# Quantised FFN weights: transposes moved out of the attention windows into a pass of their own at the head of the gate stage, by way of a DRAM scratch

## The chip, the cores and the metric

The kernel runs as one program on the 8 cores of one Trainium2 chip. Each core has a matmul engine (PE, its weight loads shown as PEld), a vector engine (DVE), a scalar engine (ACT), GpSimd (POOL) and a sync engine (SP), with DMAs issued here by SP, ACT and POOL. The cores do not talk to each other: each takes half of one batch's sequence. The metric is device time in microseconds of the slowest core, lower is better.

## The reference

Per token of x (4 x 4096 x 1024, float32): a layer norm, then `x + attention(xn) + ffn(xn)`. The attention is a chunked delta rule with short convolutions, two FIR filters (3 and 63 taps), a gate that mixes four branches, an RMS norm and an output projection. The change touches the weights of the FFN, which are quantised block by block before use:

```python
def fp4_quant_dequant(x):                  # blocks of 16 along the last dim
    scale = max(abs(xb)) / 6.0 ; scale = maximum(scale, 1e-12)
    idx = searchsorted(_MID, abs(xb / scale))
    q = _GRID[idx] * sign(xb) * scale
gate = fp4_linear(x, w_gate)               # w_gate, w_up: 2816 x 1024
y = fp4_linear(x, w_up)
return fp4_linear(silu(gate) * y, w_down)  # w_down: 1024 x 2816
```

## The kernel before

All operands are float32. The program is five stages with a barrier of all engines between them (`P.barrier()`, L338, L601, L1113, L1439, L1567):

- Stage 2 (L340 to L601): layer norm, projections q, k, v, their convolutions, into DRAM.
- Stage 3 (L608 to L1113): 16 windows of 256 tokens of the delta rule, one after the other. A window's work goes to and fro between PE and DVE through PSUM.
- Stage 4 (L1120 to L1439): FIR filters on DVE, the gate, the mix, the output projection, 8 tiles of 256 tokens. Its head (L1158 to L1194) loads w1, wo and w2 (SP queue), then ACT, DVE and PE compute a temperature and a floor in turn, and the loads of the first tile wait for that.
- Stage 5 (L1441 to L1625): the FFN. It reads the quantised and transposed weights from the DRAM buffers wgT_s, wuT_s and wdT_s.

Those buffers are made in stage 3. `p5a_jobs` (L707 to L714) lists 136 jobs, each a 128 x 512 piece of a weight: 44 of w_gate, 44 of w_up, 48 of w_down, of which 8 are 128 x 256. Each window calls `p5a_slot` (L725) three times at each of three places: behind the scaling of k and v (L866), behind the triangular solve (L987) and at the window's end, behind `win_free` (L1108). One such set of three calls is called a group here; 136 jobs are 45 groups and one job more, so 46 groups in all.

In the text of the program a slot does this, in this order:

1. For the job that was quantised one slot back or more (job k-2 in slot k): PE waits for its quantisation and for ACT's copies of the job before, and transposes it, 4 times 128 x 128, into the PSUM bank psA5 (L740, L736). ACT waits for the transposes and for all DMAs that ACT has issued so far, copies 4 times from psA5 to uqaA or uqaB (L746) and issues 4 stores of 64 KB to the target (helper `st`, L271).
2. ACT issues the load of job k into wqbA, wqbB or wqbC (helper `ld`, L268).
3. DVE waits for that load and quantises the tile in place, 20 instructions (L686 to L704).

So with three tiles the load of a job is issued while DVE still quantises the one before.

One rule of the helper class decides much of what follows. Each queue has one DMA semaphore, and a wait on it is never a wait for one transfer:

```python
    def wait(self, eng, tok):
        name, val = tok
        if name.endswith("_d"):
            val = self.cnt[name]
            self.fence_pending[name] = max(self.fence_pending.get(name, 0), val)
```

`val` is the count of everything that this queue has been given up to this line of the program, and the queue's next DMA waits for the same count too (`Prog.ins`).

After the last window, L1110 and L1111 drain the jobs that are still open.

Of the kernel before, what the change touches and what calls it, by code (L numbers as in the profile page):

```python
# [188 lines left out]
def build_nc(upto="ALL", dbg=(), skip=(), p3stop=99):  # L189
    nc = bass.Bass("TRN2", target_bir_lowering=False)  # L190
    es = contextlib.ExitStack()
    P = Prog(nc, es)

    def dram(name, shape, kind="Internal"):
        k = "ExternalOutput" if (name in dbg and kind == "Internal") else kind
        return nc.dram_tensor(name, shape, F32, kind=k).ap()

    IN = {}
# [194 lines left out]
    for pp in range(NPP):  # L393
        own = pp >= 4
        for s in range(4):
# [213 lines left out]
    sb3 = lambda name, p, f, dt=F32: es3.enter_context(nc.sbuf_tensor(name, [p, f], dt))  # L609
    ps3 = lambda name, p, f: es3.enter_context(nc.psum_tensor(name, [p, f], F32))  # L610
# [60 lines left out]
    P.waits("sync", [tpre])  # L671

    nwin_run = 1 if upto == "P3w1" else NWIN
    wqbd = [sb3("wqbA", 128, 512), sb3("wqbB", 128, 512), sb3("wqbC", 128, 512)]
    uqad = [sb3("uqaA", 128, 512), sb3("uqaB", 128, 512)]
    gqa = sb3("gqa", 128, 512)
    sga = sb3("sga", 128, 512)
    qra = sb3("qra", 128, 32)
    rca = sb3("rca", 128, 32)
    psA5 = ps3("psA5", 128, 512)  # L680

    def emit_quant_a(buf, K):
# [36 lines left out]
    t_ld = {}
    t_q = {}  # L720
    t_tr = {}
    t_ev = {}
    t_sp = {}

    def p5a_slot(drain=False):  # L725
        if p5c["tr"] < p5c["q"] - (0 if drain else 1):
            n = p5c["tr"]
            (wname, wtgt, rc, c0, K) = p5a_jobs[n]
            P.wait("tensor", t_q[n])
            P.wait("tensor", t_ev.get(n - 1))  # L730
            sname = "p5at%d" % (n % 2)
            for kc in range(K // 128):
                last = kc == K // 128 - 1
                if last:
                    P.cnt[sname] += 1
                    P.ins("tensor", lambda E, kc=kc, n=n, sname=sname: E.transpose(  # L736
                        psA5[:, kc * 128:(kc + 1) * 128],
                        wqbd[n % 3][:, kc * 128:(kc + 1) * 128], ident[:]).then_inc(P.sem[sname], 1))
                else:
                    TT(lambda E, kc=kc, n=n: E.transpose(psA5[:, kc * 128:(kc + 1) * 128],  # L740
                                                         wqbd[n % 3][:, kc * 128:(kc + 1) * 128], ident[:]))
            t_tr[n] = (sname, P.cnt[sname])
            P.wait("scalar", t_tr[n])
            P.wait("scalar", t_sp.get(n - 2))
            for kc in range(K // 128):
                P.ins("scalar", lambda E, kc=kc, n=n: E.copy(  # L746
                    uqad[n % 2][:, kc * 128:(kc + 1) * 128], psA5[:, kc * 128:(kc + 1) * 128]),
                    inc=(kc == K // 128 - 1))
            t_ev[n] = ("scalar_t", P.cnt["scalar_t"])
            for kc in range(K // 128):  # L750
                t_sp[n] = st(wtgt[c0 // 128 + kc][:, rc * 128:(rc + 1) * 128],
                             uqad[n % 2][:, kc * 128:(kc + 1) * 128], eng="scalar")
            p5c["tr"] = n + 1
        if p5c["ld"] < NJOB and p5c["ld"] - p5c["tr"] < 3:
            m = p5c["ld"]
            (wname, wtgt, rc, c0, K) = p5a_jobs[m]
            t_ld[m] = ld(wqbd[m % 3][:, 0:K], IN[wname][rc * 128:(rc + 1) * 128, c0:c0 + K], eng="scalar")
            p5c["ld"] = m + 1
        if p5c["q"] < p5c["ld"]:
            p = p5c["q"]  # L760
            (wname, wtgt, rc, c0, K) = p5a_jobs[p]
            P.wait("vector", t_ld[p])
            t_q[p] = emit_quant_a(wqbd[p % 3][:, 0:K], K)
            p5c["q"] = p + 1

    rot_banks = [psB0, psB1, psW0]
# [16 lines left out]
    for wi in range(nwin_run):  # L783
        own = wi >= NWIN // 2
        p4 = wi // 2
        off = (wi % 2) * 256
# [86 lines left out]
        for h in range(H):  # L873
            for c in range(8):
# [8 lines left out]
                for c2 in range(2):  # L883
# [6 lines left out]
                       inc=(h == H - 1 and c == 7 and c2 == 1))  # L890
# [15 lines left out]
        for lvl in range(4):  # L906
            last = (lvl == 3)
            for cc in range(4):
                for (h, c) in tiles_by_cc[cc]:
# [9 lines left out]
                       inc=(cc == 3 and (h, c) == tiles_by_cc[cc][-1]))  # L919
# [7 lines left out]
            for cc in range(4):  # L927
                for (h, c) in tiles_by_cc[cc]:
# [6 lines left out]
                    else:  # L935
# [6 lines left out]
                       inc=(cc == 3 and (h, c) == tiles_by_cc[cc][-1]))  # L942
# [178 lines left out]
    sb4 = lambda name, p, f, dt=F32: es4.enter_context(nc.sbuf_tensor(name, [p, f], dt))  # L1121
# [20 lines left out]
    statc = sb4("statc", 128, 64)  # L1142
    stF = sb4("stF", 64, 128)
    hmid2 = [sb4("hmidA", 128, 128), sb4("hmidB", 128, 128)]
    tmpP = sb4("tmpP", 128, 256)
    p4rot = {"g": 0, "ev": {}}
    p4banks_ref = []
    ptile = sb4("ptile", 128, 16)
    otm = sb4("otm", 128, 1024)
    onF = sb4("onF", 128, 8 * 128)  # L1150
# [4 lines left out]
    psQ0 = ps4("psQ0", 128, 512)  # L1155
# [40 lines left out]
    for ti in range(8):  # L1196
        T0 = ti * 256
        tl4 = []
        for ci in range(8):
            lo = T0 - 62  # L1200
            for (seg0, seg1) in ((lo, T0), (T0, T0 + 256)):
                dst0 = seg0 - lo
                t = seg0
                while t < seg1:
                    if t < 0:
                        src_row = 3 * 8 + ci
                        col = 512 + t
# [38 lines left out]
        for s in range(2):  # L1246
# [5 lines left out]
            for j0 in range(0, len(jobs), 4):  # L1252
# [34 lines left out]
            for tix in range(4):  # L1287
                c0 = tix * 16
# [8 lines left out]
            for tix in range(4):  # L1297
                c0 = tix * 16
# [205 lines left out]
    for g in range(NST + 2):  # L1504
        if g < NST:
            n0, nsz, m = stages[g]
# [34 lines left out]
        if g >= 2:  # L1541
# [51 lines left out]
    for mg in range(4):  # L1593
# [15 lines left out]
        for mm_ in range(4):  # L1609
            m = mg * 4 + mm_  # L1610
# [32 lines left out]
```

How the kernel before makes its waits and increments, by code:

```python
    def ins(self, eng, fn, inc=False, dma=False):  # L43
        tok = None
        if dma:
            name = eng + "_d"
            pend = self.fence_pending.get(name, 0)
            if pend > self.fenced.get(name, 0):
                self.q[eng].append(lambda E, name=name, v=pend: E.wait_ge(self.sem[name], v))
                self.fenced[name] = pend
            self.cnt[name] += 16
            tok = (name, self.cnt[name])
            def wrapped(E, fn=fn, name=name):
                fn(E).then_inc(self.sem[name], 16)
# [5 lines left out]
                def wrapped(E, fn=fn, name=name):  # L60
                    fn(E)
                    E.drain().then_inc(self.sem[name], 1)
# [13 lines left out]
    def wait(self, eng, tok):  # L76
        if tok is None:
            return
        name, val = tok
        if name.endswith("_d"):
            val = self.cnt[name]
            self.fence_pending[name] = max(self.fence_pending.get(name, 0), val)
        self.q[eng].append(lambda E, name=name, val=val: E.wait_ge(self.sem[name], val))
# [1 line left out]
    def waits(self, eng, toks):  # L85
        best = {}
        for t in toks:
            if t is None:
                continue
            n, v = t
            if n.endswith("_d"):
                v = self.cnt[n]
                self.fence_pending[n] = max(self.fence_pending.get(n, 0), v)
            best[n] = max(best.get(n, 0), v)
        for n, v in best.items():
            self.q[eng].append(lambda E, n=n, v=v: E.wait_ge(self.sem[n], v))
```

## Time and profile before

| | us |
|---|---|
| two timed runs | 17,484.5 and 17,606.0, median 17,545.3 |
| the profiled execution, its own time | 17,447.8 |
| its span on the slowest core (core 5) | 17,446.3 |
| spans of the 8 cores | 17,272.2 to 17,446.3 |
| busy on that core: PE, DVE, ACT | 8,393.3, 7,990.6, 984.4 |
| stage 3, first slot to last DVE work | some 3,307 to 9,667 |
| head of stage 4 | 9,671 to 9,728 |

A busy time is a sum over the whole span; it does not say which engine a stage waits for. A row of the timeline gives start, duration, engine, line, operation, and in brackets how long the engine stood idle before it and what ended the idle time. Rows with ACTq, SPq or POOLq are the issuing of a DMA, not its transfer.

### The profile page before, as it was taken

What the parts mean: (1) busy time and instruction counts of PE and PEld (TensorE: products, weight loads), DVE (VectorE), ACT (ScalarE), POOL (GpSimd) and SP (SyncE); (2) the same over time, 40 slices, a digit from 0 to 9 for tenths busy, and PEclk for the clock granted to TensorE, in tenths of its full rate; (3) what the DMA queues carried; (4) which work ended last, traced back from release to release, by engine and by line L of the source; (5) the groups of instructions that cost most, each with busy time, mean ns of one, the idle gap of its engine ahead of it and who ended that gap; (6) DMA issues with size and microseconds to landing.
All of it is one profiled execution on the core that took longest, in us unless ns stands there. A gap on an engine that the chain in (4) does not pass through costs nothing.

```text
span 17446.3 us, 137048 instructions; the slowest of 8 cores (17272.2 to 17446.3 us)
## 1 busy us (share of the span) xinstructions
PE 8393.3 (48%) x42878; PEld 4900.4 (28%) x42878; DVE 7990.6 (46%) x15867; ACT 984.4 (6%) x3169; POOL 553.5 (3%) x1036
## 2 busy tenths in 40 slices
PE   4555454555544555555556132113212317997665
PEld 1222121333333333333334022112101213444222
DVE  3344555443444444434443645664665464766000
ACT  1111111000000000000000000000000000000000
POOL 0000000000000000000000000000000000111111
PEclk8777676655555555555555566556656657988776
DMA  1000000000000000000000100000000001011001
GB/s 52 18 23 26 27 28 23 24 16 16 24 18 20 17 19 21 21 20 23 21 20 17 39 13 6 9 11 13 6 9 11 13 6 49 27 34 49 27 27 33
DMA packets 269947, 382.57 MB, mean 22 GB/s; under 512 B 58374, under 2 KB 188358, under 8 KB 268138
## 3 DMA queue, kind: packets, MB, share of 16 engines
q1 hardware_dynamic: 122922, 166.01, 3.0%
q0 software_dynamic: 48384, 130.16, 2.2%
q10 hardware_dynamic: 97920, 77.64, 1.4%
q8 instruction: 349, 5.72, 0.1%
q14 instruction: 372, 3.05, 0.1%
HBM read 232.01 MB, written 141.62 MB: 21 GB/s over the span
## 4 chain that ended last, share of the span: by engine, by line
PE 41%; DVE 38%; issue 7%; DMA 5%; DVEq 3%; ACT 2%; SPq 1%; ACTq 1%; POOL 1%; POOLq 0%
DVE lng L1238 11%; PE psB L535 5%; PE psF L1600 3%; PE psW L1050 2%; PE psF L1518 2%; PE psF L1522 2%; DVE gqa L701 2%; DVEq L69 2%; PE psB L974 2%; PE psB L1320 2%; PE psB L1600 2%; DVE gqa L698 2%; PE psQ L1423 2%; SPq L268 1%; DVE upb L1063 1%
## 5 line engine op out<-in xcount | busy, mean ns | idle before, releaser
L1238 DVE SCALAR_TENSOR_TENSOR lng<-vwin,firw_l,lng 128x256 f32<-128x256 f32 x3968 | 1920.6, 484 | 307.5 <-issue 13.3
L1265 PE MATMUL psB<-identt,shrt 128*128 128x128 f32 x63 | 14.4, 355 | 1563.6 <-DVEq L103 1563.6
L1614 DVE TENSOR_TENSOR y<-y,psB 128x512 f32<-128x512 f32 x8 | 5.5, 688 | 1288.4 <-DMA y<-y_s 975.5
L1050 PE MATMUL psW<-upb,PTt 128*32 128x256 f32 (+3 forms) x896 | 418.3, 565 | 338.9 <-DVEq L62 338.9
L913 PE MATMUL psW<-Lp,Up 32*32 32x32 f32 x4096 | 405.4, 237 | 364.3 <-DVEq L62 364.3
L1600 PE MATMUL psB<-wdr,hqk 128*128 128x512 f32 x352 | 308.1, 1028 | 543.2 <-DMA hqk<-hqT_s 383.4
L1063 DVE SCALAR_TENSOR_TENSOR upb<-psW,lamcol,upb 32x256 f32<-32x256 f32 x448 | 215.9, 482 | 727.3 <-PE psW L1057 434.3
L535 PE MATMUL psB<-xnT,wk_t 128*128 128x512 f32 x1024 | 516.5, 668 | 60.6 <-DVEq L62 44.9
L1600 PE MATMUL psF<-wdr,hqk 128*128 128x512 f32 x1056 | 542.9, 669 | 0.0
L1518 PE MATMUL psF<-wgk,xq 128*128 128x512 f32 (+1 forms) x1024 | 462.0, 610 | 56.1 <-DMA wuk<-wuT_s 40.3
L913 PEld LDWEIGHTS psW<-Lp,Up 32*32 32x32 f32 x4096 | 384.4, 150 | 370.7 <-issue 370.7
L535 PE MATMUL psB<-xnT,wv_t 128*128 128x512 f32 x1024 | 466.1, 616 | 28.1 <-DVEq L62 28.1
L1265 PE MATMUL psQ<-identt,shrt 128*128 128x128 f32 x33 | 7.4, 345 | 939.6 <-DVEq L103 939.6
L1522 PE MATMUL psF<-wuk,xq 128*128 128x512 f32 (+1 forms) x1024 | 455.5, 603 | 0.0
L938 PE MATMUL psW<-Dst,i32t 32*32 32x32 f32 x4096 | 405.4, 237 | 98.9 <-DVEq L62 98.9
L1265 PEld LDWEIGHTS psB<-identt,shrt 128*128 128x128 f32 x63 | 9.8, 184 | 1571.7 <-issue 1571.7
L938 PEld LDWEIGHTS psW<-Dst,i32t 32*32 32x32 f32 x4096 | 384.3, 150 | 105.6 <-issue 105.6
L740 PE MATMUL psA<-identt,wqbA 128*128 128x128 f32 x122 | 36.8, 431 | 773.9 <-DVEq L62 772.5
L916 PE MATMUL psW<-Up,Lp 32*32 32x32 f32 x4096 | 405.9, 236 | 0.0
L940 PE MATMUL psW<-Dst,Lp 32*32 32x32 f32 x4096 | 405.9, 236 | 0.0
L467 PE MATMUL psT<-identt,xn_tm 128*128 128x128 f32 x192 | 55.1, 425 | 705.3 <-DVEq L62 705.3
L940 PEld LDWEIGHTS psW<-Dst,Lp 32*32 32x32 f32 x4096 | 386.3, 152 | 0.0
(431 smaller groups left out, 16745.8 us busy)
## 6 DMA issues: line engine op xcount, KB each, us to landing
hqk<-hqT_s POOLq DMA_DIRECT2D x352, 64.0 KB, 2.2
x_tm<-x SPq DMA_DIRECT2D x32, 512.0 KB
khat_s<-kbuf POOLq DMA_DIRECT2D x64, 256.0 KB, 2.7
v_s<-vbuf POOLq DMA_DIRECT2D x64, 256.0 KB, 2.3
kw<-khat_s SPq DMA_DIRECT2D x128, 128.0 KB
vw<-v_s SPq DMA_DIRECT2D x128, 128.0 KB
hqT_s<-hqbA POOLq DMA_DIRECT2D x176, 64.0 KB, 1.9
hqT_s<-hqbB POOLq DMA_DIRECT2D x176, 64.0 KB, 2.0
```

The lines of the kernel that those rows point to most:

```text
L69: E.drain()
L535: TT(lambda E, wt=wt, ki=ki, mi=mi, pb=pb: E.matmul(psP[pb][:], wt[:, ki * 1024 + mi * 128: ki * 1024 + (mi + 1) * 128], xnT[:, ki * 512:( ...
L913: TT(lambda E, L_t=L_t, U_t=U_t, rb=rb, cb=cb: E.matmul(psW2[rb:rb + 32, cb:cb + 32], U_t, L_t, start=True, stop=True, tile_position=(rb, ...
L916: TT(lambda E, L_t=L_t, U_t=U_t, rb=rb, cb=cb: E.matmul(psW2[rb:rb + 32, 256 + cb:256 + cb + 32], L_t, U_t, start=True, stop=True, tile_po ...
L938: TT(lambda E, i_t=i_t, D_t=D_t, outap=outap, tp=tp: E.matmul(outap, i_t, D_t, start=True, stop=False, tile_position=tp))
L940: TT(lambda E, L_t=L_t, D_t=D_t, outap=outap, tp=tp: E.matmul(outap, L_t, D_t, start=False, stop=True, tile_position=tp), inc=(cc == 3 and ...
L1050: TT(lambda E, h=h, j=j, nk=nk: E.matmul(psW1[32 * (j % 4):32 * (j % 4) + 32, 0:256], PTt[0:nk, 0 * 256 + j * 32: 0 * 256 + j * 32 + 32], ...
L1063: V(lambda E, h=h, j=j: E.scalar_tensor_tensor(upb[32 * (j % 4):32 * (j % 4) + 32, (h * 2 + j // 4) * 256 + 0:(h * 2 + j // 4) * 256 + 256 ...
L1238: V(lambda E, ci=ci, base=base, j=j: E.scalar_tensor_tensor(lng[:, ci * 256:(ci + 1) * 256], vwin[:, base + j: base + 256 + j], firw_l[:, ...
L1518: TT(lambda E, m=m, kc=kc, nsz=nsz, a5=a5: E.matmul(psF[a5][:, 0:nsz], xq5[:, kc * 2048 + m * 128: kc * 2048 + (m + 1) * 128], wgk[:, kc * ...
L1522: TT(lambda E, m=m, kc=kc, nsz=nsz, b5=b5: E.matmul(psF[b5][:, 0:nsz], xq5[:, kc * 2048 + m * 128: kc * 2048 + (m + 1) * 128], wuk[:, kc * ...
L1600: TT(lambda E, mm_=mm_, nn=nn, kc=kc, pb=pb: E.matmul(psF[mm_ * 2 + nn][:, 0:512], hqk[pb][:, mm_ * 128:(mm_ + 1) * 128], wdr[:, kc * 1024 ...
```

## The change

Stage 3 no longer transposes weights. A slot now stores the quantised tile as it is (one DMA, 128 x 512) into a DRAM scratch, qsp_s, and loads the next one; there are two tiles instead of three, and a load waits for the store out of its tile. PSUM bank psA5 and the tiles uqaA, uqaB and wqbC are gone. At the head of stage 4, between the issue of that stage's weight loads and the first wait for them, a new loop of ACT and PE reads the scratch back in 264 pieces (256 of which there are two to each full job, and one to each of the 8 short ones), transposes each piece, copies it out of PSUM and stores it to the old targets. It uses the banks psQ0, psB0 and psB1 in turn, which the rest of stage 4 uses after it. An unused tile and an unused list are dropped.

```diff
+    qsp_s = dram("qsp_s", [136, 128, 512])
-    wqbd = [sb3("wqbA", 128, 512), sb3("wqbB", 128, 512), sb3("wqbC", 128, 512)]
-    uqad = [sb3("uqaA", 128, 512), sb3("uqaB", 128, 512)]
+    wqbd = [sb3("wqbA", 128, 512), sb3("wqbB", 128, 512)]
-    psA5 = ps3("psA5", 128, 512)
     def p5a_slot(drain=False):
-        if p5c["tr"] < p5c["q"] - (0 if drain else 1):
+        if p5c["tr"] < p5c["q"]:
             n = p5c["tr"]
             (wname, wtgt, rc, c0, K) = p5a_jobs[n]
-            P.wait("tensor", t_q[n])
-            P.wait("tensor", t_ev.get(n - 1))
...
-            P.wait("scalar", t_tr[n])
-            P.wait("scalar", t_sp.get(n - 2))
-            for kc in range(K // 128):
-                P.ins("scalar", lambda E, kc=kc, n=n: E.copy(
-                    uqad[n % 2][:, kc * 128:(kc + 1) * 128], psA5[:, kc * 128:(kc + 1) * 128]),
-                    inc=(kc == K // 128 - 1))
-            t_ev[n] = ("scalar_t", P.cnt["scalar_t"])
-            for kc in range(K // 128):
-                t_sp[n] = st(wtgt[c0 // 128 + kc][:, rc * 128:(rc + 1) * 128],
-                             uqad[n % 2][:, kc * 128:(kc + 1) * 128], eng="scalar")
+            P.wait("scalar", t_q[n])
+            t_sp[n] = st(qsp_s[n][:, 0:K], wqbd[n % 2][:, 0:K], eng="scalar")
             p5c["tr"] = n + 1
-        if p5c["ld"] < NJOB and p5c["ld"] - p5c["tr"] < 3:
+        if p5c["ld"] < NJOB and p5c["ld"] - p5c["tr"] < 2:
             m = p5c["ld"]
             (wname, wtgt, rc, c0, K) = p5a_jobs[m]
-            t_ld[m] = ld(wqbd[m % 3][:, 0:K], IN[wname][rc * 128:(rc + 1) * 128, c0:c0 + K], eng="scalar")
+            P.wait("scalar", t_sp.get(m - 2))
+            t_ld[m] = ld(wqbd[m % 2][:, 0:K], IN[wname][rc * 128:(rc + 1) * 128, c0:c0 + K], eng="scalar")
...
     t4l.append(ld(misc[0:1, 0:16], IN["floorp"]))
+    rb5 = [sb4("rb5A", 128, 256), sb4("rb5B", 128, 256)]
+    uqr = [sb4("uqrA", 128, 256), sb4("uqrB", 128, 256)]
...
+    for n in range(NSUB + 2):
+        if n >= 2:
+            j = n - 2
+            (ji, wtgt, rc, sc0, off, Ks) = p5a_subs[j]
+            bank = [psQ0, psB0, psB1][j % 3]
+            P.wait("tensor", evt.get(j - 3))
+            P.wait("tensor", rlt[j])
...
+            trt[j] = (sname, P.cnt[sname])
+            P.wait("scalar", trt[j])
+            P.wait("scalar", ("scalar_d", P.cnt["scalar_d"]))
+            for kc in range(Ks // 128):
+                P.ins("scalar", lambda E, kc=kc, j=j, bank=bank: E.copy(
+                    uqr[j % 2][:, kc * 128:(kc + 1) * 128], bank[:, kc * 128:(kc + 1) * 128]),
+                      inc=(kc == Ks // 128 - 1))
+            evt[j] = ("scalar_t", P.cnt["scalar_t"])
+            for kc in range(Ks // 128):
+                st(wtgt[sc0 // 128 + kc][:, rc * 128:(rc + 1) * 128],
+                   uqr[j % 2][:, kc * 128:(kc + 1) * 128], eng="scalar")
+        if n < NSUB:
+            (ji, wtgt, rc, sc0, off, Ks) = p5a_subs[n]
+            P.wait("scalar", trt.get(n - 2))
+            rlt[n] = ld(rb5[n % 2][:, 0:Ks], qsp_s[ji][:, off:off + Ks], eng="scalar")
     P.waits("scalar", t4l)
     P.waits("vector", t4l)
     P.waits("tensor", t4l)
```

The lines above `...` in the new loop are the PE transposes, two to a piece. In the rows below, line numbers of the kernel after are its own.

ACT's own order in a group of stage 3, before. psA is the bank psA5, uqa the tile of the transposed piece, wqb that of the loaded weight.

```order
L746 COPY uqaB<-psA 128x128 [waits p5at1,scalar_d]
L746 COPY uqaB<-psA 128x128 x3
L271 DMA wgT_s<-uqaB 128x128 [waits scalar_d]
L271 DMA wgT_s<-uqaB 128x128 x3
L268 DMA wqbA<-wg 128x512
L746 COPY uqaA<-psA 128x128 [waits p5at0,scalar_d]
```

The load behind the stores waits for nothing. The same place after:

```order
L272 DMA qsp_s<-wqbA 128x512 [waits vector_t,scalar_d]
L269 DMA wqbB<-wg 128x512 [waits scalar_d]
L272 DMA qsp_s<-wqbB 128x512 [waits vector_t,scalar_d]
L269 DMA wqbA<-wg 128x512 [waits scalar_d]
L272 DMA qsp_s<-wqbA 128x512 [waits vector_t,scalar_d]
L269 DMA wqbB<-wg 128x512 [waits scalar_d]
```

Each store now waits for DVE's quantisation (vector_t), and each load waits for ACT's DMA count, in which that store is the latest. The copies and the four small stores have left the place.

PE at the group in the middle of a window, before:

```order
L974 MATMUL psB<-DfinPad,kbT 128x32 x7
L740 MATMUL psA<-identt,wqbB 128x128 [waits vector_t,scalar_t]
L740 MATMUL psA<-identt,wqbB 128x128 x2
L736 MATMUL psA<-identt,wqbB 128x128
L740 MATMUL psA<-identt,wqbC 128x128 [waits vector_t,scalar_t]
...
L740 MATMUL psA<-identt,wqbA 128x128 [waits vector_t,scalar_t]
L740 MATMUL psA<-identt,wqbA 128x128 x2
L736 MATMUL psA<-identt,wqbA 128x128
L992 MATMUL psW<-S_t,wf 128x256 [waits vector_t]
```

These transposes are gone from stage 3. ACT at the head of stage 4 after, where the Exp of the temperature was the first instruction before:

```order
L269 DMA rb5A<-qsp_s 128x256 [waits scalar_d,sync_t,vector_t,scalar_t,tensor_t,gpsimd_t]
L269 DMA rb5B<-qsp_s 128x256
L1182 COPY uqrA<-psQ 128x128 [waits p5at0,scalar_d]
L1182 COPY uqrA<-psQ 128x128
L272 DMA wgT_s<-uqrA 128x128 [waits scalar_d]
L272 DMA wgT_s<-uqrA 128x128
L269 DMA rb5A<-qsp_s 128x256 [waits p5at0]
L1182 COPY uqrB<-psB 128x128 [waits p5at1,scalar_d]
...
L272 DMA wdT_s<-uqrB 128x128
L1200 ACTIVATE tmp<-tmp 4x1 [waits sync_d]
```

ACT issues the next load behind the stores, and the next copies wait for all of them. L1200, the Exp, stands behind the whole loop. PE in the same loop:

```order
L1176 MATMUL psQ<-identt,rb5B 128x128 [waits scalar_t,scalar_d]
L1172 MATMUL psQ<-identt,rb5B 128x128
L1176 MATMUL psB<-identt,rb5A 128x128 [waits scalar_t,scalar_d]
L1172 MATMUL psB<-identt,rb5A 128x128
```

Each pair waits for ACT's DMA count as it stands at that line of the program.

## Rows read from the trace of the kernel before

**Rows 1.** The page: shares of the chain that ended last, by engine.

```profile
PE 41%; DVE 38%; issue 7%; DMA 5%; DVEq 3%; ACT 2%; SPq 1%; ACTq 1%; POOL 1%; POOLq 0%
```

**Rows 2.** Stage 3 as one stretch: us, busy PE, PEld, DVE, ACT, POOL, PEclk, DMA share, GB/s.

```profile
3300.00:9671.00 6371.00, 3372.70 (x28316) 2355.88 (x28314) 2591.24 (x5175) 212.56 (x1033) 34.54 (x64) 0.54 0.06 19
```

**Rows 3.** Timeline of DVE, group at a window's end.

```profile
7198.42 0.35 DVE L1101 TENSOR_SCALAR S_t<-S_t,lamcol 128x256 f32<-128x256 f32 x1
7208.51 0.69 DVE L686 TENSOR_REDUCE qra<-wqbA 128x32 f32<-128x512 f32 x1 [9.74 <-DMA wqbA<-wu]
...
7221.47 0.69 DVE L686 TENSOR_REDUCE qra<-wqbB 128x32 f32<-128x512 f32 x1 [0.28 <-issue]
```

**Rows 4.** Waits before L686: us, times, over all of stage 3.

```profile
  DMA wqbA<-wu: 119.8, 15
  DMA wqbA<-wd: 119.1, 16
  DMA wqbA<-wg: 112.9, 14
```

**Rows 5.** The page: PE's transposes of weight tiles, one of three groups.

```profile
L740 PE MATMUL psA<-identt,wqbA 128*128 128x128 f32 x122 | 36.8, 431 | 773.9 <-DVEq L62 772.5
```

**Rows 6.** Timeline of SP: the first load of the next window.

```profile
7199.01 0.32 SPq L268 DMA_DIRECT2D kw<-khat_s  x1
```

**Rows 7.** DMA issues: line, count, KB each, median us to landing.

```profile
v_s<-vbuf POOLq DMA_DIRECT2D x64, 256.0 KB, 2.3
...
y_s<-otm ACTq DMA_DIRECT2D x16, 512.0 KB, 2.6
```

**Rows 8.** Timelines of ACT and DVE: a window's first group.

```profile
7269.55 0.43 ACT L844 COPY vT<-psW 128x128 f32<-128x128 f32 x2
...
7287.06 0.45 ACTq L268 DMA_DIRECT2D wqbA<-wd  x1
...
7290.05 0.69 DVE L686 TENSOR_REDUCE qra<-wqbA 128x32 f32<-128x512 f32 x1 [7.37 <-DMA wqbA<-wd]
```

**Rows 9.** The stretch in which SP loads the next window.

```profile
7199.00:7214.00 15.00, 2.17 (x8) 1.43 (x8) 4.71 (x10) 1.55 (x8) 0.00 (x0) 0.50 0.89 277
```

**Rows 10.** Timeline of ACT: a load of 256 KB, one of 128 KB, a two-piece copy.

```profile
7203.11 0.47 ACTq L268 DMA_DIRECT2D wqbA<-wu  x1
7208.40 0.77 ACT L746 COPY uqaA<-psA 128x128 f32<-128x128 f32 x4 [7.24 <-DMA wqbA<-wu]
...
7432.85 0.45 ACTq L268 DMA_DIRECT2D wqbA<-wd  x1
7435.16 0.78 ACT L746 COPY uqaA<-psA 128x128 f32<-128x128 f32 x4 [4.25 <-DMA wqbA<-wd]
...
7445.28 0.43 ACT L746 COPY uqaB<-psA 128x128 f32<-128x128 f32 x2 [9.34 <-PE psA L736]
7445.85 0.92 ACTq L271 DMA_DIRECT2D wdT_s<-uqaB  x2
7446.80 0.45 ACTq L268 DMA_DIRECT2D wqbC<-wd  x1
```

**Rows 11.** Timeline of all engines, end of stage 3 and head of stage 4.

```profile
9666.89 0.35 DVE L1101 TENSOR_SCALAR S_t<-S_t,lamcol 128x256 f32<-128x256 f32 x1
9667.64 0.18 PEld L740 LDWEIGHTS psA<-identt,wqbA 128*128 128x128 f32 x1 [2.15 <-issue]
...
9668.47 0.43 ACT L746 COPY uqaB<-psA 128x128 f32<-128x128 f32 x2 [263.35 <-PE psA L736]
...
9671.38 5.99 SPq L268 DMA_DIRECT2D w_t<-w  x9
...
9720.48 1.28 ACT L1174 ACT_TABLE_LOAD   x1 [51.58 <-DMA misct<-floorp]
```

**Rows 12.** Timeline of ACT: the latest-landing of the eight 128 KB loads.

```profile
9401.04 0.45 ACTq L268 DMA_DIRECT2D wqbA<-wd  x1
9404.35 0.77 ACT L746 COPY uqaA<-psA 128x128 f32<-128x128 f32 x4 [5.25 <-DMA wqbA<-wd]
```

More of the change, by code:

```diff
@@ L725, in p5a_slot @@
     def p5a_slot(drain=False):
-        if p5c["tr"] < p5c["q"] - (0 if drain else 1):
+        if p5c["tr"] < p5c["q"]:
             n = p5c["tr"]
             (wname, wtgt, rc, c0, K) = p5a_jobs[n]
-            P.wait("tensor", t_q[n])
-            P.wait("tensor", t_ev.get(n - 1))
-            sname = "p5at%d" % (n % 2)
-            for kc in range(K // 128):
[L733 to L742, printed above, removed]
-            P.wait("scalar", t_tr[n])
-            P.wait("scalar", t_sp.get(n - 2))
-            for kc in range(K // 128):
-                P.ins("scalar", lambda E, kc=kc, n=n: E.copy(
-                    uqad[n % 2][:, kc * 128:(kc + 1) * 128], psA5[:, kc * 128:(kc + 1) * 128]),
-                    inc=(kc == K // 128 - 1))
-            t_ev[n] = ("scalar_t", P.cnt["scalar_t"])
-            for kc in range(K // 128):
-                t_sp[n] = st(wtgt[c0 // 128 + kc][:, rc * 128:(rc + 1) * 128],
-                             uqad[n % 2][:, kc * 128:(kc + 1) * 128], eng="scalar")
+            P.wait("scalar", t_q[n])
+            t_sp[n] = st(qsp_s[n][:, 0:K], wqbd[n % 2][:, 0:K], eng="scalar")
             p5c["tr"] = n + 1
-        if p5c["ld"] < NJOB and p5c["ld"] - p5c["tr"] < 3:
+        if p5c["ld"] < NJOB and p5c["ld"] - p5c["tr"] < 2:
             m = p5c["ld"]
             (wname, wtgt, rc, c0, K) = p5a_jobs[m]
-            t_ld[m] = ld(wqbd[m % 3][:, 0:K], IN[wname][rc * 128:(rc + 1) * 128, c0:c0 + K], eng="scalar")
+            P.wait("scalar", t_sp.get(m - 2))
+            t_ld[m] = ld(wqbd[m % 2][:, 0:K], IN[wname][rc * 128:(rc + 1) * 128, c0:c0 + K], eng="scalar")
             p5c["ld"] = m + 1
@@ L762, in p5a_slot @@
             P.wait("vector", t_ld[p])
-            t_q[p] = emit_quant_a(wqbd[p % 3][:, 0:K], K)
+            t_q[p] = emit_quant_a(wqbd[p % 2][:, 0:K], K)
             p5c["q"] = p + 1
@@ L1144, in build_nc @@
     hmid2 = [sb4("hmidA", 128, 128), sb4("hmidB", 128, 128)]
-    tmpP = sb4("tmpP", 128, 256)
     p4rot = {"g": 0, "ev": {}}
-    p4banks_ref = []
     ptile = sb4("ptile", 128, 16)
@@ L1170, in build_nc @@
     t4l.append(ld(misc[0:1, 0:16], IN["floorp"]))
+    rb5 = [sb4("rb5A", 128, 256), sb4("rb5B", 128, 256)]
+    uqr = [sb4("uqrA", 128, 256), sb4("uqrB", 128, 256)]
+    p5a_subs = []
+    for (ji, (wname, wtgt, rc, c0, K)) in enumerate(p5a_jobs):
+        off = 0
+        while off < K:
+            Ks = min(256, K - off)
+            p5a_subs.append((ji, wtgt, rc, c0 + off, off, Ks))
+            off += Ks
+    NSUB = len(p5a_subs)
+    rlt = {}
+    trt = {}
+    evt = {}
+    for n in range(NSUB + 2):
[5 more added lines that the diff above has]
+            P.wait("tensor", rlt[j])
+            sname = "p5at%d" % (j % 2)
+            for kc in range(Ks // 128):
+                if kc == Ks // 128 - 1:
+                    P.cnt[sname] += 1
+                    P.ins("tensor", lambda E, kc=kc, j=j, bank=bank, sname=sname: E.transpose(
+                        bank[:, kc * 128:(kc + 1) * 128], rb5[j % 2][:, kc * 128:(kc + 1) * 128],
+                        ident[:]).then_inc(P.sem[sname], 1))
+                else:
+                    TT(lambda E, kc=kc, j=j, bank=bank: E.transpose(
+                        bank[:, kc * 128:(kc + 1) * 128], rb5[j % 2][:, kc * 128:(kc + 1) * 128], ident[:]))
+            trt[j] = (sname, P.cnt[sname])
[6 more added lines that the diff above has]
+            evt[j] = ("scalar_t", P.cnt["scalar_t"])
+            for kc in range(Ks // 128):
+                st(wtgt[sc0 // 128 + kc][:, rc * 128:(rc + 1) * 128],
[4 more added lines that the diff above has]
+            rlt[n] = ld(rb5[n % 2][:, 0:Ks], qsp_s[ji][:, off:off + Ks], eng="scalar")
+    p4rot["ev"][-3] = evt[NSUB - 3]
+    p4rot["ev"][-2] = evt[NSUB - 2]
+    p4rot["ev"][-1] = evt[NSUB - 1]
     P.waits("scalar", t4l)
```

## The prediction

> **What bounds the kernel now.** I read the chain that ended last first. It gives PE 41% and DVE 38% of the span [rows 1], so no single engine is the bound. In stage 3 (6,371 us) PE is busy 3,373 and DVE 2,591 [rows 2]: together not quite the stretch, and mostly in turn. So the question is what DVE and PE wait for around the weight jobs. The timeline of DVE at a window's end shows it. The window's last scaling ends at 7198.77, the first quantisation of the group starts at 7208.51 after 9.74 us of idling for the load of its tile, and the second starts 0.28 us after the first [rows 3]. That is the pattern of all groups: the first load is late, because in the program it stands behind this group's first transposes and copies; the two others land under a running quantisation. Over stage 3 the late first loads cost DVE 119.8 + 119.1 + 112.9 = 351.8 us in 45 waits [rows 4], 7.8 us each. This is on the path: all that PE does next needs DVE.
>
> There is a row that invites a wrong reading: PE idles 773.9 us ahead of its weight transposes of one tile, nearly all of it for DVE [rows 5]. Taking the transposes out of stage 3 doesn't give that back. PE waits there for the scalings or the quantisation that DVE is still busy with, and the next thing that PE does waits for the same DVE.
>
> **Stage 3, what goes.** DVE's 20 instructions per job stay. PE's 528 transposes and ACT's 528 copies move, but they lay under DVE's quantisations, so I count nothing for them. What does go is the late first load. In the new order ACT stores job k-1 and then loads job k as soon as DVE has finished job k-1, so for the groups in the middle and at the end of a window this happens some 100 us ahead. For a window's first group both stand behind ACT's copies of k and v, which end at 7269.98, and DVE's scalings then last to 7290.05 - 7.37 = 7282.68 [rows 8], 12.7 us for two transfers of under 3. All 45 waits shrink to an ordinary gap of about 0.25: 45 x (7.82 - 0.25) = 341 us less.
>
> **Stage 3, what comes.** Inside a group the store of job k-1 now waits for DVE, the load of job k waits for that store to land, and DVE waits for the load. Behind the waiting store on ACT stand only that load, the next pair and the next window's copies, which nobody needs sooner. DVE itself is stopped twice in each full group: 136 jobs less 46 first ones are 90 stops. One stop is made of:
> - DVE's end to a DMA issue on another queue, 0.25: 7198.77 to 7199.01 on SP [rows 3, 6].
> - The 256 KB store. Before has none from ACT's queue. 256 KB from POOL land in 2.3, 512 KB from ACT in 2.6 [rows 7]. With the wake-up of the waiting engine I take 2.6; the ends are 2.3 and 2.9.
> - The 256 KB load, issue to first use by DVE: 7287.06 to 7290.05, 2.99 [rows 8]. It could be 2.7 or, where SP is loading a window, 5.3 [rows 10].
> - Less the 0.28 that stands there today [rows 3].
>
> That is 5.56 a stop, and 90 x 5.56 = 500 us. At a window's end the first stop now comes at about 7212, 13 us behind 7199, where SP's loads still fill the DMA engines (share 0.89 up to 7214) [rows 9]; I add 1 us in 15 groups, 15 us. The ends for a stop are 5.0 and 6.5, so 450 to 585 us in all. It can't be below nothing: the order puts the two transfers one behind the other, between two instructions of DVE.
>
> The Trainium skill (DMA: Bandwidth & Descriptors, Anatomy of one DMA) states a fit of about 2.0 us plus the bytes at 436 GB/s for one DMA, most of it completion and not transfer. It is fitted for GpSimd's path. By it 256 KB would take 2.6, both ways; the load's row here says 2.99 with the wake-up, so by the page a stop would be some 0.3 shorter and the sum some 27 us less. The measured row decides. The page's advice to batch transfers speaks against the 264 small loads below.
>
> At the stage's end the last job's transposes, copies and stores keep the barrier from 9667.24, where DVE is done, to 9671.38 [rows 11]. The new last store lies far ahead of it: 3.5 us less. **Stage 3 in sum: -341 + 500 + 15 - 3.5 = +171 us.**
>
> **The new loop.** 128 full jobs give two pieces, 8 short ones one: 264. Its tiles are in pairs and its banks in threes, so it looks pipelined. It isn't: every wait on ACT's DMA count is for all that ACT has issued, so the transposes of piece j also wait for the load of piece j+1, which ACT issued as its last act of the round before. Each round is one closed chain:
> - Issue of a 128 KB load to the next engine's start, 2.31: 7432.85 to 7435.16 [rows 10]. Of the eight such loads five took 2.28 to 2.32, two beside SP's loads 4.2 and 4.4, and one, alone, 3.31 [rows 12]. The stores issued just before it land sooner.
> - Two transposes with ACT's wake-up, 0.83: 9667.64 to 9668.47 [rows 11].
> - Two copies up to the first store's issue, 0.57, then two store issues up to the load's issue, 0.95: 7445.28, 7445.85, 7446.80 [rows 10].
>
> That is 4.66 a round, and 264 x 4.66 = 1,230 us. SP's weight loads fill the DMA engines for the first 49 us or so; there a load takes 5.29 in place of 2.9 (7203.11 to 7208.40) [rows 10], so 7 rounds cost 2.4 more, 17 us. The first two loads add 5. What the loop covers: ACT sat from 9671.4 to 9720.5 waiting for the weights [rows 11], 49 us. Nothing else lies beside it. DVE's first instruction of stage 4 waits for ACT's Exp, which is now behind the loop, and the first FIR tile waits for the token after that; DVE's long FIR work is there to cover the loop and is not let at it. **The loop in sum: 1,230 + 17 + 5 - 49 = +1,203 us.** The ends: 4.4 a round if a wake-up is quicker than read, 5.7 if loads land like the slowest of the eight, 3.31 [rows 12]: 1,135 to 1,480 us.
>
> **Sum.** 171 + 1,203 = +1,374. On the profiled execution's own 17,447.8 this makes 18,822. The timed runs' median, 17,545, is 97 above it; the same step on it is 18,919. I forecast 18,900, 8% slower. About 2% (351 us) is what a measurement of this kernel can tell from no change.
>
> **Rivals.**
> A, not slower: the waits cost nothing, so that the change doesn't stop anyone. The place is the loop. If the loads ran ahead, a round would cost ACT's own work, 0.57 + 0.95 + 0.45 = 2.0, and 264 rounds 528 us; if the stores and loads in stage 3 were hidden too, the sum is 528 + 22 - 49 - 341 - 3.5 = +157, so 17,700, no change. It decides from a round of 2.7 us downwards; real gain needs under 1.5, less than ACT's own work. For it: three banks, two tiles, a long queue. Against it: the printed waits, and the fact that ACT's copies in the trace already start only when the load before has landed [rows 10].
> B, slower landings. All 8 cores now run many small DMAs at the same moment, in lockstep, on shared DRAM. For it: one of eight loads took 3.31 [rows 12]. Against: a core moves 256 KB in 4.7 us, 55 GB/s, and it moved 277 while windows load [rows 9]. At 3.31 a round is 5.66, 264 us more: 19,170. The same page (Latency and other measured facts) has DRAM latency rise from 0.2 us to 2 us under high load, which would be more still; no run here shows it.
> C, the PE clock. In stage 3 PE has a mean granted clock of 0.54 [rows 2], so it runs at 1.2 GHz but for 8% of the time, some 510 us, at 2.4 GHz. PE now stands still some 11 us longer in each group. If that took all of the fast share away, the work in it would double: 510 x 3,373/6,371 = 270 us more, 19,170. Against it: PE has next to nothing to do through each group's three quantisations of 13 us (7208.51 to 7221.47 for one) [rows 3], and yet got that share. By the Trainium skill (TensorE: Matmul & The Clock Gate, Part 1) the array starts at the half clock and falls back to it after idling; by that rule too nothing changes where it has long fallen back. In the loop the clock is taken as low already.
>
> **How the numbers follow.** The forecast's case has 0.79, with its own ends at 18,700 (rounds of 4.4, stops of 5.0, and the profiled execution's level) and 19,100. B has 0.11, C 0.06, A 0.04, of which 0.01 is for a real gain. The range is 18,680 to 19,250: the low end of the sum, and B with somewhat long stops. Faster by over 2%: 0.01; within 2%: 0.03; slower: 0.96.
>
> **What would show it.** Right: a stretch of about 1,250 us at stage 4's head in which DVE does nothing, PE and ACT are busy under a fifth each, and ACT's load issues are 4.6 to 4.8 us apart; the wait before the first quantisation of a group gone, and 90 waits of 5 to 6 us before the others, each ended by the load; stage 4's tiles and stage 5 as long as now. Wrong: rounds near 2 us (A), near 5.7 (B); a stage 3 longer by over 300 us with a clock below 0.54 (C); or stops in stage 3 well under 5 us.

## The result and the profile after

The kernel after takes 18,910 us (median of 11 runs, 18,724 to 19,057), the kernel before 17,530 (median of 10). The ratio is 1.0771, with a 95% interval of 1.0718 to 1.0823. Some executions of any kernel are slower, with a lower granted clock on one die or both, and every ratio here is made from the others alone. The forecast was 18,900 in a range of 18,680 to 19,250.

The chain that ended last, by engine, from the page of after (its span is 18,827.2 us, on core 0):

```profile
PE 39%; DVE 35%; DMA 10%; issue 7%; DVEq 3%; ACTq 2%; ACT 2%; SPq 1%; POOL 1%; POOLq 0%
```

Against [rows 1] one share has grown by much: DMA, from 5% to 10%. The DMA engines are not busy for it (a mean of 24 GB/s over the span, 21 before). The chain now goes through the landing of single transfers.

The waits of DVE ahead of the first instruction of a quantisation (L685, answers to [rows 4]): what ended them, us, times.

```profile
  DMA wqbA<-wd: 89.5, 16
  DMA wqbB<-wd: 86.9, 16
  DMA wqbA<-wu: 79.2, 15
  DMA wqbB<-wg: 74.7, 15
  DMA wqbB<-wu: 73.2, 14
  DMA wqbA<-wg: 71.9, 14
  issue: 15.0, 46
```

Before, 45 waits for the first load of a group made 351.8 us, and the other 91 gaps were ordinary ones:

```profile
  issue: 26.0, 91
```

Now 90 waits make 475.4 us, 5.28 each, and all 46 firsts are ordinary gaps, 0.33 us each.

One group of after at a window's end, DVE and ACT (answers to [rows 3]):

```profile
5241.42 0.35 DVE L1079 TENSOR_SCALAR S_t<-S_t,lamcol 128x256 f32<-128x256 f32 x1
5242.15 0.69 DVE L685 TENSOR_REDUCE qra<-wqbA 128x32 f32<-128x512 f32 x1 [0.37 <-issue]
...
5254.13 0.69 DVE L703 TENSOR_TENSOR wqbA<-gqa,qra 128x512 f32<-128x512 f32 x1
5259.80 0.69 DVE L685 TENSOR_REDUCE qra<-wqbB 128x32 f32<-128x512 f32 x1 [4.98 <-DMA wqbB<-wg]
```

```profile
5254.98 0.33 ACTq L272 DMA_DIRECT2D qsp_s<-wqbA  x1
5257.15 0.34 ACTq L269 DMA_DIRECT2D wqbB<-wg  x1
```

The first quantisation starts at once, where it waited 9.74 us before. Then DVE ends at 5254.82, the store is issued 0.16 later, the load 2.17 after that, and DVE has its tile 2.65 after that: 4.98 us of standing still. This stop is a little shorter than the mean of 5.28.

One round of the new loop, all engines:

```profile
10505.45 0.40 ACTq L269 DMA_DIRECT2D rb5A<-qsp_s  x1
10507.67 0.18 PEld L1176 LDWEIGHTS psB<-identt,rb5B 128*128 128x128 f32 x1 [4.24 <-issue]
10507.70 0.45 PE L1176 MATMUL psB<-identt,rb5B 128*128 128x128 f32 x1 [3.87 <-DMA rb5A<-qsp_s]
...
10508.50 0.43 ACT L1182 COPY uqrB<-psB 128x128 f32<-128x128 f32 x2 [4.09 <-PE psB L1172]
10509.08 0.81 ACTq L272 DMA_DIRECT2D wuT_s<-uqrB  x2
10509.98 0.40 ACTq L269 DMA_DIRECT2D rb5B<-qsp_s  x1
```

Look at the third line: PE transposes the piece in rb5B, and what it waited for is the load of rb5A, the next piece. That is the shared count at work. This round is 10505.45 to 10509.98, 4.53 us. The mean is higher: from the copies of the fifth piece (9859.25) to those of the last (11059.02) 259 rounds pass, 4.63 us each.

The steady part of the loop as one stretch (columns as in [rows 2]), and the wait of DVE for the whole of it:

```profile
9860.00:11060.00 1200.00, 171.16 (x518) 74.89 (x518) 0.00 (x0) 112.88 (x518) 0.00 (x0) 0.50 0.20 57
```

```profile
DVE tmp L1202 <- ACTq L62: 1255.2, 1, 1255.2
```

PE is busy for a seventh, ACT for a tenth, DVE not at all, and the DMA engines for a fifth. No engine is the bound. The order is.

Worked out from the first and last starts of the lines on each core, medians of 8 cores, in us:

| | before | after | difference | forecast |
|---|---|---|---|---|
| stage 3, first scaling of k to last scaling of S | 6,343 | 6,456 | +112 | +171, of it -3.5 behind this span's end |
| from there to the Exp at stage 4's head | 52 | 1,251 | +1,199 | +1,203 |
| Exp to the last output addition of stage 4 | 4,768 | 4,798 | +30 | 0 |

The two places that the change touches make +1,311. The timed difference is 1,351 by the ratio and 1,381 by the two medians. The rest lies in stages whose code is the same: by the same medians over cores stage 3 starts 34 us later, stage 4 takes the 30 of the table, and the gate stage of the FFN 59 more (the last section has more on that).

### The profile page after: what moved, and what is told of

Its sections match the earlier page's. It is cut to its first block, busy times and chain, and to the rows that moved or that the text cites. A ratio compares the mean times of both kernels' runs of the same rounds, so it can differ in the third digit from the quotient of the medians.

```text
span 18827.2 us, 139020 instructions; the slowest of 8 cores (18663.4 to 18827.2 us)
## 1 busy us (share of the span) xinstructions
PE 8477.8 (45%) x42878; PEld 4898.3 (26%) x42878; DVE 7990.1 (42%) x15867; ACT 996.0 (5%) x3169; POOL 553.5 (3%) x1036
## 4 chain that ended last, share of the span: by engine, by line
PE 39%; DVE 35%; DMA 10%; issue 7%; DVEq 3%; ACTq 2%; ACT 2%; SPq 1%; POOL 1%; POOLq 0%
DVE lng L1264 10%; PE psB L536 4%; PE psF L1626 3%; PE psF L1544 2%; PE psW L1028 2%; PE psF L1548 2%; DVE gqa L700 2%; DVEq L69 2%; PE psB L952 2%; PE psB L1346 2%; PE psB L1626 2%; DMA rb5A<-qsp_s 2%; DMA rb5B<-qsp_s 2%; DVE gqa L697 1%; PE psQ L1449 1%
## 5 line engine op out<-in xcount | busy, mean ns | idle before, releaser
L894 PEld LDWEIGHTS psW<-Up,Lp 32*32 32x32 f32 x4096 | 386.2, 152 | 0.0
```

Source lines behind the costliest of these rows:

```text
L894: TT(lambda E, L_t=L_t, U_t=U_t, rb=rb, cb=cb: E.matmul(psW2[rb:rb + 32, 256 + cb:256 + cb + 32], L_t, U_t, start=True, stop=True, tile_po ...
```

## The experiments

A ratio is always against the kernel before, timed on the same chip beside it. In e2 and e4 to e10 a helper issues DMAs on semaphores of their own:

```diff
+    def dma_own(dst, src, name, eng="scalar"):
+        P.cnt[name] += 16
+        P.q[eng].append(lambda E, d=dst, s=src, name=name: E.dma_start(out=d, in_=s).then_inc(P.sem[name], 16))
+        P.seq += 1
+        return (name, P.cnt[name])
```

### e1: the loop twice

```diff
+    p5a_subs = p5a_subs + p5a_subs
     NSUB = len(p5a_subs)
```

> The kernel after with the list of pieces doubled, so that the loop at the head of stage 4 makes every piece twice; the second pass writes the same values again. Theory (each round is one closed chain of a load's landing, two transposes, two copies and three DMA issues, beside nothing): the second pass costs 264 x 4.54 us = 1,199 us, the round read from the profile after, so some 20,110 us and 1.145 to 1.15 of before. Rival (the cost is a one-off, from weight loads and a cold start of the stage): under 600 us more.

Measured: 20,076 us, 1.1455 (1.1373 to 1.1537). DVE's wait for the loop on core 0:

```profile
DVE tmp L1203 <- ACTq L62: 2469.5, 1, 2469.5
```

1,214 us more than with one pass, 4.6 a round. The loop's cost is its rounds, not an opening cost: the second pass has no weight loads beside it and is no cheaper.

### e2: each tile its own semaphore in the loop

```diff
-            P.wait("scalar", ("scalar_d", P.cnt["scalar_d"]))
+            P.wait("scalar", ust.get(j - 2))
...
-            rlt[n] = ld(rb5[n % 2][:, 0:Ks], qsp_s[ji][:, off:off + Ks], eng="scalar")
+            rlt[n] = dma_own(rb5[n % 2][:, 0:Ks], qsp_s[ji][:, off:off + Ks], "rl%d" % (n % 2))
```

> The kernel after with one semaphore for each of the loop's two load tiles and two store tiles, so that the transposes of a piece wait for its own load alone and the load of the next piece may be in the air meanwhile; tiles, banks, transfers and instructions are the same. Theory (the shared count closes the chain): two loads in flight make the round half of 2.3 + 0.8 + 0.6 + 0.9 = 4.6 us, so 2.3; the loop falls from 1,249 to some 640 us, the kernel to 18,300 and 1.044. Rival (the transfers as such are the bound: small pieces, 8 cores on shared DRAM at once): the round stays at 4.5 and the ratio at 1.077.

Measured: 18,271 us, 1.0444 (1.0375 to 1.0513); from stage 3's end to the Exp 653 us in place of 1,251. Its timeline, ACT and PE:

```profile
10102.72 0.39 ACTq L276 DMA_DIRECT2D rb5A<-qsp_s  x1
10102.98 0.18 PEld L1183 LDWEIGHTS psQ<-identt,rb5B 128*128 128x128 f32 x1 [2.31 <-issue]
10103.01 0.45 PE L1183 MATMUL psQ<-identt,rb5B 128*128 128x128 f32 x1 [1.94 <-DMA rb5B<-qsp_s]
...
10105.24 0.18 PEld L1183 LDWEIGHTS psB<-identt,rb5A 128*128 128x128 f32 x1 [1.97 <-issue]
```

PE now starts on rb5B right behind the issue of rb5A's load, and waits for rb5B's own load. Transfers, tiles and instructions are those of after; only what is waited for has changed, and half of the loop is gone. The bytes and the size of the pieces were not the bound. (The stores have semaphores of their own too, so the run does not say how much of it is the load's wait and how much the stores'.)

### e7: four tiles

```diff
-    rb5 = [sb4("rb5A", 128, 256), sb4("rb5B", 128, 256)]
-    uqr = [sb4("uqrA", 128, 256), sb4("uqrB", 128, 256)]
+    rb5 = [dtm[:, _i * 256:(_i + 1) * 256] for _i in range(4)]
+    uqr = [stm4[:, _i * 256:(_i + 1) * 256] for _i in range(4)]
...
-    for n in range(NSUB + 2):
+    for n in range(NSUB + 4):
```

> As e2, with four load tiles and four store tiles (laid on tiles that stage 4 uses later). Theory (with two tiles a round is half of the chain, 2.3 us; with four, ACT's own queue is the bound: two copies up to the first store 0.57, two stores and a load to issue 1.3): 1.9 us a round, the loop some 100 us shorter than in e2, 18,170 and 1.038. Rival (DMA completions of small pieces come no faster than one piece in 2.3 us): as e2, 1.044.

Measured: 18,249 us, 1.0287 (1.0180 to 1.0394), loop and head 564 us. The timed interval holds the expected 1.038 at its edge; the stretch in the trace is the sharper evidence, 89 us under e2's where some 100 were expected. ACT in it:

```profile
10099.88 0.81 ACTq L276 DMA_DIRECT2D wuT_s<-stm  x2
10100.78 0.40 ACTq L276 DMA_DIRECT2D dtm<-qsp_s  x1
...
10101.33 0.43 ACT L1189 COPY stm<-psB 128x128 f32<-128x128 f32 x2 [1.53 <-issue]
10101.85 0.81 ACTq L276 DMA_DIRECT2D wuT_s<-stm  x2
```

The copies wait for nothing but ACT's own issuing. This round is 1.97 us (the mean of all is 2.1), and this is the floor of ACT's queue of which rival A spoke (2.0).

### e12: larger pieces, shared count kept

```diff
-            Ks = min(256, K - off)
+            Ks = min(512, K - off)
```

The two load tiles and the two store tiles are larger and lie, as in e7, on tiles that stage 4 writes later, so the loop ends with one wait more, for its last stores. e11 was the same without that wait, and gave no time.

> The kernel after with pieces of 512 columns in the loop where the job has them: 136 rounds in place of 264, with the same bytes, transposes, copies and stores, and the shared count as it is (one wait more at the loop's end, since the tiles lie on tiles of stage 4). Theory (a round is a sum of its legs): load of 256 KB 2.65, four transposes with wake-up 1.27, four copies up to the first store 0.92, four stores to the load's issue 1.75, together 6.6 us; 128 x 6.6 + 8 x 4.5 = 880 against 1,199, so 320 less, 18,590 and 1.059. Rival (bytes or the number of stores set the time): as after, 1.077.

Measured: 18,512 us, 1.0545 (1.0429 to 1.0662), loop and head 953 us, 298 less. One round:

```profile
10205.35 0.40 ACTq L269 DMA_DIRECT2D dtm<-qsp_s  x1
10208.18 0.50 PEld L1176 LDWEIGHTS psB<-identt,dtm 128*128 128x128 f32 x3 [6.16 <-issue]
...
10209.44 0.77 ACT L1182 COPY stm<-psB 128x128 f32<-128x128 f32 x4 [6.10 <-PE psB L1172]
10210.36 1.78 ACTq L272 DMA_DIRECT2D wuT_s<-stm  x4
10212.22 0.40 ACTq L269 DMA_DIRECT2D dtm<-qsp_s  x1
```

Legs of 2.83, 1.26, 0.92 and 1.86: 6.87 a round against 6.6 expected. The legs add up as a closed chain says they must. Twice the bytes cost 0.5 us more on the load (median landing 2.7 in place of 2.2). The rest of it is paid once a round, and there are half as many rounds.

### e3: the loop under the FIR filters

The loop's body is cut out of stage 4's head and put into the tile loop, ahead of where PE waits for the FIR:

```diff
+        c_lo, c_hi = ti * 33, (ti + 1) * 33 if ti < 7 else NSUB + 2
+        P.wait("tensor", ("scalar_t", P.cnt["scalar_t"]))
+        for n in range(c_lo, c_hi):
...
+        P.wait("tensor", evt[c_hi - 3])
         P.wait("tensor", tfir)
```

> The kernel after with the loop cut into 8 pieces of 33 rounds, each put on ACT and PE at the place where they wait for a tile's FIR filters on DVE (some 315 us a tile); the rounds themselves are unchanged at 4.54 us, shared count and all. Theory (the loop costs what it costs because nothing lies beside it): 33 x 4.54 = 150 us hide under each FIR stretch; the head of stage 4 is again some 55 us, so -1,195 us, 17,650 to 17,700 and 1.005 to 1.01, what is left being stage 3's +110. Rival (the loop's PE and ACT work and DMAs slow DVE or the tile loads): above 1.02.

Measured: 17,667 us (10 runs), 1.0102 (1.0053 to 1.0151). From stage 3's end to the Exp 50 us, as before. ACT and DVE under the first tile:

```profile
10003.42 0.43 ACT L1256 COPY uqrA<-psB 128x128 f32<-128x128 f32 x2 [4.14 <-PE psB L1246]
10004.00 0.81 ACTq L272 DMA_DIRECT2D wgT_s<-uqrA  x2
10004.90 0.39 ACTq L269 DMA_DIRECT2D rb5A<-qsp_s  x1
10007.88 0.44 ACT L1256 COPY uqrB<-psB 128x128 f32<-128x128 f32 x2 [4.02 <-PE psB L1246]
```

```profile
9999.98 12.23 DVE L1228 SCALAR_TENSOR_TENSOR lng<-vwin,firw_l,lng 128x256 f32<-128x256 f32 x22
```

The rounds are as slow as ever, 4.46 us from copy to copy, and cost nothing, since DVE filters beside them without a gap. So the loop has its price of 1,200 us only where nothing lies beside it. What stays is stage 3's share.

### e5: one leg of the stop

```diff
-        if p5c["ld"] < NJOB and p5c["ld"] - p5c["tr"] < 2:
+        while p5c["ld"] < NJOB and p5c["ld"] < p5c["q"] + 1:
...
-            P.wait("scalar", t_sp.get(m - 2))
-            t_ld[m] = ld(wqbd[m % 2][:, 0:K], ...
+            P.wait("scalar", t_sp.get(m - 3))
+            t_ld[m] = dma_own(wqbd[m % 3][:, 0:K], ...
```

> The kernel after with a third weight tile in stage 3 and one semaphore for each tile's load and store: the load of job k is still issued behind the store of job k-1, but no longer waits for it to land. Theory (a stop is the landing of the store and then of the load, 5.28 us in 90 stops): the store's leg of some 2.2 us less 0.4 for its issue goes, so stops of 3.4 us, stage 3 shorter by 90 x 1.9 = 170 us, 18,740 and 1.069. Rival (the load alone makes the stop, since the store is done by then): no change, 1.079.

Measured: 18,866 us, 1.0685 (1.0632 to 1.0738). Stage 3 is 6,337 us, 119 less than after. The waits ahead of the quantisations:

```profile
  DMA wqbB<-wd: 63.9, 16
  DMA wqbB<-wg: 58.9, 15
  DMA wqbC<-wu: 57.2, 15
  DMA wqbC<-wd: 56.9, 16
  DMA wqbB<-wu: 56.7, 14
  DMA wqbC<-wg: 52.8, 14
```

In sum 346.4, 3.85 us a stop against 5.28: the store's leg is worth 1.43 us net, not the 1.9 expected, since the load now runs beside the store and takes longer: in one stop it is issued at 5057.04, 0.41 behind the store, and DVE starts at 5059.99, 2.95 later in place of 2.65. The ratio alone (1.069 expected) would have hidden that.

### e6: loads one slot ahead

```diff
+        while p5c["ld"] < NJOB and p5c["ld"] < p5c["q"] + 2:
```

> As e5, and each load is issued one slot ahead. Theory: all 90 stops fall to an ordinary gap of 0.28 us, 90 x 5.0 = 450 us less, 18,460 and 1.053; stage 3 is then 340 us shorter than before, and what is left over before is the loop alone. Rival (stage 3 has another bound close behind, so that freed waits turn up on PE): less than 300 us.

Measured: 18,482 us, 1.0467 (1.0431 to 1.0503). Stage 3 is 6,004 us: 452 less than after, 340 less than before. The row of waits is one line:

```profile
  issue: 40.7, 136
```

### e4: loads ahead in the kernel before

```diff
-        if p5c["ld"] < NJOB and p5c["ld"] - p5c["tr"] < 3:
+        while p5c["ld"] < NJOB and p5c["ld"] < p5c["q"] + 2 and p5c["ld"] - p5c["tr"] < 3:
```

> The kernel before (transposes stay in stage 3), with the load of each weight tile issued one slot ahead and one semaphore for each tile, so that a group's first load is in place before DVE asks for it. Theory (the 45 late first loads stand on the path): the 352 to 355 us of waits ahead of the first quantisations go, 340 less, 17,190 and 0.981. Rival (PE's transposes and copies would have held DVE there in any case): 0.99 or above.

Measured: 17,246 us, 0.984 (0.974 to 0.994). Stage 3 is 6,008 us, 335 less than before; the waits for wqbA [rows 4] are gone:

```profile
  issue: 40.1, 134
  DMA wqbB<-wd: 3.4, 2
```

The transposes are still in stage 3 here, 528 of them, and it takes as long as in e6, where they are not. So the 773.9 us of [rows 5] were never there to be had. e4's own semaphores also let ACT copy earlier; since e6 has no copies in stage 3 and takes the same time, that is not where the gain comes from.

### e8, e9 and e10: both parts together, and against e4

e8 is e3's place of the loop with e6's slots.

> e3 and e6 together: the move of the transposes to stage 4 kept, under the FIR stretches, and stage 3's loads ahead. Theory (the costs add: stage 3 340 us shorter than before, the loop hidden but for what e3 left, some 50 us): 17,250 and 0.984, the same as e4, which leaves the transposes where they were. Rival (stage 3 also gains from losing PE's 528 transposes and ACT's copies): below 0.975.

Measured: 17,278 us, 0.977 (0.972 to 0.982). That is lower than e4's 0.984 and would leave room for a gain of the move itself, so both kernels ran again beside each other, with more runs.

> The kernel of e4 again, beside e10 on one chip, since e4 (0.984) and e8 (0.977) ran in different company. Theory (stage 3 lasts the same 6,007 us with and without the transposes in it): 0.981, and the same as e10 within 0.5%. Rival (moving the transposes away has a gain of its own): e10 lower by 0.7% or more.

> The kernel of e8 again. Theory: 0.981, as e9. Rival: 0.975 or below.

Measured: e9 17,317 us and e10 17,266 (before 17,532), e10's ratio 0.9864 (0.981 to 0.992); no interval is on record for e9. Of the runs that a ratio counts, e9 has two, median 17,199 (0.985 of before's), and e10 four, median 17,230: by these e9 is the faster one, and each kernel's runs spread over 2%. Stage 3 has a median of 6,016 us in e9 and 6,011 in e10. No own gain of the move can be seen; one below half a percent, the width of e10's interval to either side, is not ruled out. Both kernels are faster than before by 1 to 2% (0.977 to 0.986); e4 does it with the smaller change and without a scratch.

## Why the prediction was right, point by point

- **What bounds it** held. e4 takes the 45 late first loads away, the waits ahead of the quantisations fall from 377.8 to 43.5 us, and stage 3 gets 335 us shorter, where 341 were forecast for these waits.
- **Transposes and copies at nothing** held: e4 and e6 have the same stage 3 within 5 us, with and without them.
- **The loop as a closed chain beside nothing** held, and each half of that sentence has its own run. e2 opens the chain, 1,251 to 653 us. e3 leaves it closed and gives it cover, and the cost is gone. Its forecast, +1,203, came out at +1,199, with two small errors that cancel. The mean round is 4.63 for 4.66, which makes 8 us less over 264. On core 0 its four legs have means of 2.30, 0.84, 0.58 and 0.91, where 2.31, 0.83, 0.57 and 0.95 were taken, so the whole error is in the last, the issue of the two stores. (The round shown above is a quick one, with a load's leg of 2.22.) The opening beside SP's loads is dearer than taken: the fifth piece's copies begin at 9859.25, 51.8 us after the first load's issue, where five mean rounds are 23.2, so 29 us in place of 22.

```profile
9807.44 0.35 ACTq L269 DMA_DIRECT2D rb5A<-qsp_s  x1
...
9817.24 0.43 ACT L1182 COPY uqrA<-psQ 128x128 f32<-128x128 f32 x2 [283.59 <-PE psQ L1172]
...
9859.25 0.43 ACT L1182 COPY uqrA<-psB 128x128 f32<-128x128 f32 x2 [4.46 <-PE psB L1172]
...
11059.02 0.43 ACT L1182 COPY uqrB<-psB 128x128 f32<-128x128 f32 x2 [3.62 <-PE psB L1172]
```

- **The stops in stage 3** were the mis-sized term: "That is 5.56 a stop, and 90 x 5.56 = 500 us", with 15 for contention. The waits went from 377.8 us (351.8 and 26.0 of ordinary gaps) to 490.4 (475.4 and 15.0), so +113 where -341 + 515 = +174 was forecast. Net of the gaps that stood there before, the 90 stops made 449 us, 4.99 each, just under the low end of 450 that the prediction gave for them. The 15 us for contention can be seen on core 0, where the first stops at a window's end last 6.1 us and the others 5.1, but hardly on core 3 (5.4 and 5.1). The miss is in the legs. By the group shown above, the store takes 2.17 for the 2.6 taken, DVE's end to the issue 0.16 for 0.25, the load 2.65 for 2.99. The page has 68 of these stores from wqbA in one row: a store of 256 KB from ACT's queue lands in 2.0 us.

```profile
qsp_s<-wqbA ACTq DMA_DIRECT2D x68, 256.0 KB, 2.0
...
rb5A<-qsp_s ACTq DMA_DIRECT2D x132, 128.0 KB, 2.2
```

  I had taken the store's price from the two nearest rows, 2.3 and 2.6 [rows 7], with a wake-up on top: 2.6, with ends of 2.3 and 2.9. The rows are of another queue and another size, and the store came in below both; a bound below them would have been right. The load lands sooner than before too, with medians of 2.5 to 2.7 us for 256 KB where they were 2.8 to 3.0; before, each load was issued behind four small stores, and whether that is the reason was not tried. By the Trainium skill's fit (DMA: Bandwidth & Descriptors, Anatomy of one DMA), which is for GpSimd's path, the store would be an estimated 2.6 us too; from ACT's queue it is 2.0 here, so the fit does not carry over to this queue.
- **Rivals.** A's floor of 2.0 us exists (1.97 in e7), but only with four tiles and own semaphores, and even then the loop costs over 500 us; A would have needed e3's place. B did not happen: the steady loop has a mean round of 4.63, where B had 5.66. C did not happen: the granted clock of stage 3 is 0.54 as before, on core 5 of after:

```profile
3305.00:9752.00 6447.00, 3211.05 (x27766) 2254.35 (x27766) 2591.35 (x5175) 104.26 (x480) 34.54 (x64) 0.54 0.06 19
```

- **The total** agrees with the forecast better than its parts do, and that is luck: stage 3 came out some 60 us low, and the stages whose code is the same 40 to 70 high, which the prediction had at nothing.

## What to carry to other kernels

Count the loads that can be in the air from what the waits name, not from the number of tiles. One semaphore per queue, waited for at its full count, turns any number of buffers into one, and each round then costs the sum of all its legs. Before moving work out of a stage for an engine's sake, ask whether its idle row is a wait for another engine; here the gain that was found (335 us of stage 3, 1 to 2% in the timed runs) was one load issued a slot earlier. The moved work cost 1,200 us because its rounds were a closed chain and nothing could run beside them: opening the chain took half of that away (e2), a place beside other work took all of it (e3).

## What the runs showed of the hardware that I had not expected

- A 256 KB store from SBUF to DRAM lands sooner (2.0 us) than a 256 KB load of the same queue (medians of 2.5 to 2.7 in the list of DMA issues of after), though one might expect the write to be the slow one.
- The FFN's gate stage, with the same instructions in all kernels, takes 1,407 to 1,663 us (last output addition of stage 4 to last SiLU, over the cores of all profiled executions), and the two cores of a pair (0 and 1, 2 and 3, and so on) agree within 21 us, most of them within 5, while pairs of one die don't. The granted clock goes with it. In after, core 0 (1,556 us) and core 2 (1,408 us) in that stage:

```profile
15900.00:17380.00 1480.00, 1398.21 (x3354) 670.10 (x3353) 1046.73 (x1847) 121.56 (x439) 183.39 (x344) 0.86 0.09 29
```

```profile
15900.00:17300.00 1400.00, 1271.06 (x3424) 626.51 (x3423) 1075.57 (x1920) 123.97 (x449) 193.82 (x364) 0.95 0.10 33
```

  The 148 us between them are 10% of this stage. The lower mean comes from stretches at a granted clock of 0.81: core 0 has it from 16435 to 16710, with PE busy 271 of 275 us, where core 2 has 1.00 from 16400 to 16620, with PE busy 218 of 220. In the clock records of the trace core 0 spends 876 us of this stage at 0.81 and core 2 none; 876 x 0.19 = 166 us, an estimate of what this costs, is about the difference. Between the shortest and the longest of these stages lie 256 us, 1.5% of the kernel. So part of the spread of timed runs can come from here, and the spans of the two changed stages tell more than the ratios. What sets a pair's clock was not tried and stays open.
